# First attention: TensorE's other work between the scores by query and by key, values over three steps, both row copies on ScalarE, half masks

### What does this kernel compute?

```python
# first attention: B = 8 sequences, S = 512 tokens, 16 heads of 8 channels
q, k = apply_rope(q, cos, sin), apply_rope(k, cos, sin)
scores = jnp.einsum('bhqd,bhkd->bhqk', q, k) / jnp.sqrt(8.)
causal = jnp.tril(jnp.ones((S, S), dtype=bool))
scores = jnp.where(causal, scores, -jnp.inf)
probs = jax.nn.softmax(scores, axis=-1)
attn = jnp.einsum('bhqk,bhkd->bhqd', probs, v)
# ... output projection, then a mixture of experts, a second layer's
# attention by a delta rule, and a second mixture of experts
```

### What was edited?

- A mask matmul of z = 1 for the scores by query writes columns 64 to 127 of the diagonal block only; for the scores by key the matmul of z = 0 writes columns 0 to 63 only. The other one of each writes all 128.
- The transposes of the shifts, the values and the transposes to tokens stand before by_key of their step and not behind it.
- The values of two pairs are spread over three steps: key blocks 0, then 1, then 2 and 3 in the first step of the next pair (before: 0, then 1 to 3). The copy of the values on ScalarE moves from step k = 0 to k = 1.
- ScalarE makes both row copies of a pair; VectorE made one of them. The transposes of the shifts now wait for the copies of the pair before, and not of the pair before that.

```diff
--- before.py
+++ after.py
@@ -596,12 +596,14 @@
         @block.tensor
         def _(pe):
             def masks(out, steps, kind, diagonal):
+                some = (slice(0, P), slice(P // 2, P)) if kind == 1 else (slice(0, P // 2), slice(0, P))
                 for c, i in steps:
                     at = c + diagonal(i)
                     for z in range(2):
+                        lo, hi = some[z].start, some[z].stop
                         for h, hh in enumerate(HALVES):
-                            last = nc.tensor.matmul(out[:, h, at:at + P], st["halfb"][hh, 0, z, :],
-                                                    st["halfb"][hh, kind, z, :], start=False, stop=z == 1,
+                            last = nc.tensor.matmul(out[:, h, at + lo:at + hi], st["halfb"][hh, 0, z, :],
+                                                    st["halfb"][hh, kind, z, lo:hi], start=False, stop=z == 1,
                                                     skip_group_check=True)
                 return last
 
@@ -625,7 +627,7 @@
             def turn_shifts(n):
 
                 pe.wait_ge(shift_ready, n + 1)
-                after(pe, rows_ready, 2 * (n - 1))
+                after(pe, rows_ready, 2 * n)
                 for i in range(NB):
                     last = nc.tensor.transpose(rows_ps[0:3 * SHIFT + 2, n % 2, i * P:(i + 1) * P], shift2[n % 2][:, i, :],
                                                st["identb"][:, :])
@@ -673,15 +675,17 @@
                 n, k = g // 3, g % 3
                 if g + 3 * ahead < 3 * n_pairs:
                     by_query(g + 3 * ahead)
-                by_key(g)
                 if k == 0 and n + 1 < n_pairs:
                     turn_shifts(n + 1)
                 if k == 1 and n % 2 == 0 and n >= 2:
                     values(n // 2 - 1, (0,))
                 if k == 2 and n % 2 == 0 and n >= 2:
-                    values(n // 2 - 1, (1, 2, 3))
+                    values(n // 2 - 1, (1,))
+                if k == 0 and n % 2 == 1 and n >= 3:
+                    values(n // 2 - 1, (2, 3))
                 if k == 2 and n % 2 == 1 and n >= 3:
                     by_token(n // 2 - 1)
+                by_key(g)
             values(n_pairs // 2 - 1, range(NB))
             by_token(n_pairs // 2 - 1)
 
@@ -705,12 +709,6 @@
                 v.wait_ge(high_ready, n + 1)
                 nc.vector.tensor_tensor(low, shift[n % 2][:, :, :], high, ALU.subtract).then_inc(shift_ready, 1)
 
-            def copy_rows(n):
-                v.wait_ge(rowsT_done, n + 1)
-                b, p = n // per_seq, n % per_seq
-                nc.vector.tensor_copy(qs[shift_rows[1], b % 2, p, :], rows_ps[shift_rows[1], n % 2, :])\
-                    .then_inc(rows_ready, 1)
-
             def normed(q):
                 v.wait_ge(o_done, q + 1)
                 b, h = q // 4, (q % 4) * 4
@@ -731,15 +729,12 @@
                 for k in range(3):
                     maxima(3 * n + k)
                 split(n)
-            copy_rows(0)
             for g in range(3 * n_pairs):
                 n, k = g // 3, g % 3
                 if g + 3 * ahead < 3 * n_pairs:
                     maxima(g + 3 * ahead)
                     if k == 2:
                         split(n + ahead)
-                if k == 1 and n + 1 < n_pairs:
-                    copy_rows(n + 1)
                 if k == 2 and n % 2 == 1 and n >= 3:
                     normed(n // 2 - 1)
             normed(n_pairs // 2 - 1)
@@ -749,7 +744,8 @@
             def copy_rows(n):
                 a.wait_ge(rowsT_done, n + 1)
                 b, p = n // per_seq, n % per_seq
-                nc.scalar.copy(qs[shift_rows[0], b % 2, p, :], rows_ps[shift_rows[0], n % 2, :]).then_inc(rows_ready, 1)
+                for h in range(2):
+                    nc.scalar.copy(qs[shift_rows[h], b % 2, p, :], rows_ps[shift_rows[h], n % 2, :]).then_inc(rows_ready, 1)
 
             def exps(g):
 
@@ -772,7 +768,7 @@
                 exps(g)
                 if k == 0 and n + 1 < n_pairs:
                     copy_rows(n + 1)
-                if k == 0 and n % 2 == 1 and n >= 3:
+                if k == 1 and n % 2 == 1 and n >= 3:
                     copy_values(n // 2 - 1)
             copy_values(n_pairs // 2 - 1)
```

### What did one profiled run look like?

How to read it: one execution, slowest core, us unless ns; L and a number is a source line. 1 busy time by engine, 2 the same in 40 slices (tenths; PEclk the granted TensorE clock), 3 DMA queues, 4 the chain that set the end, 5 groups by cost and what they waited for, 6 DMA issues and landing times. The chain is left out here.

```text
span 2802.1 us, 44350 instructions
## 1 busy us (share of the span) xinstructions
PE 2046.1 (73%) x15645; PEld 1291.9 (46%) x15645; DVE 1803.4 (64%) x3620; ACT 1189.8 (42%) x2637; POOL 997.6 (36%) x1227
## 2 busy tenths in 40 slices
PE   5488888899999999997665822774346636759990
PEld 2244444355555555553444721543234424438880
DVE  8788887567667667664654544797976649933333
ACT  3366656456556556554411323342123325633330
POOL 4612120455555555553473375000000016733330
PEclk8689999799999999999557955786565657869995
DMA  3311120942244040000015833234232211225543
GB/s 120 100 27 38 33 47 2 267 155 81 90 155 139 17 169 5 1 1 1 29 52 175 277 93 93 52 95 158 91 101 69 61 46 36 48 84 183 182 149 94
DMA packets 208740, 253.25 MB, mean 90 GB/s; under 512 B 80134, under 2 KB 185770, under 8 KB 207178
## 3 DMA queue, kind: packets, MB, share of 16 engines
q1 hardware_dynamic: 173834, 201.69, 24.5%
q0 software_dynamic: 15008, 34.31, 4.0%
q10 hardware_dynamic: 19680, 14.42, 1.6%
HBM read 193.03 MB, written 125.41 MB: 114 GB/s over the span
## 5 line engine op out<-in xcount | busy, mean ns | idle before, releaser
L1104 ACT ACTIVATE a_p<-a_s_ps,a_nmax 128x512 f32<-128x512 f32 (+3 forms) x512 | 266.8, 546 | 98.4 <-DVE a_nmax L1018 98.4
L1018 DVE TENSOR_REDUCE a_nmax<-a_s_ps 128x2 f32<-128x1024 f32 (+3 forms) x256 | 204.8, 821 | 138.5 <-PE a_s_ps L919 133.6
L1076 POOL TENSOR_SCALAR a_p<-a_p,a_rden 128x512 f32<-128x512 f32 (+3 forms) x512 | 262.6, 532 | 12.0 <-DVE a_rden L1025 11.9
L696 DVE TENSOR_REDUCE a_shift<-a_s_ps 128x2 f32<-128x1024 f32 (+3 forms) x256 | 202.0, 819 | 54.8 <-PE a_s_ps L603 53.0
L1115 ACT COPY a_e<-a_pt_ps 128x1024 f32<-128x1024 f32 (+3 forms) x256 | 174.5, 713 | 110.1 <-PE a_pt_ps L932 110.1
L761 ACT ACTIVATE a_e<-a_s_ps 128x1024 f32<-128x1024 f32 (+1 forms) x192 | 166.0, 884 | 110.4 <-PE a_s_ps L603 110.1
L932 PEld LDWEIGHTS a_pt_ps<-ident,a_p 128*128 128x128 f32 x1280 | 147.3, 141 | 126.6 <-issue 67.6
L914 PE MATMUL a_s_ps<-a_kT,a_qT 64*128 64x512 f32 (+3 forms) x1024 | 191.3, 469 | 7.0 <-ACT a_p L1104 2.3
L932 PE MATMUL a_pt_ps<-ident,a_p 128*128 128x128 f32 x1280 | 173.9, 275 | 17.3 <-ACT a_e L1115 17.3
L3143 DVE TENSOR_TENSOR f_act<-f_silu,f_gu 128x256 f32<-128x256 f32 x156 | 65.6, 421 | 167.7 <-ACT f_silu L3122 167.5
L1069 POOL TENSOR_TENSOR a_qT<-a_t 128x512 f32<-128x512 f32 x64 | 81.1, 1268 | 232.3 <-DVE a_t L1011 164.5
(11 more groups left out here) (505 smaller groups left out, 5008.1 us busy)
## 6 DMA issues: line engine op xcount, KB each, us to landing
f_w<-in_wgud SPq DMA_DIRECT2D x39, 768.0 KB, 4.4
l_band<-in_fir_long SPq DMA_DIRECT2D x16, 768.0 KB, 3.9
x_w<-in_w POOLq DMA_DIRECT2D x78, 128.5 KB, 3.7
x_xr<-x_d SPq DMA_DIRECT2D x78, 128.0 KB, 3.7
y_d<-x_yr ACTq DMA_DIRECT2D x78, 128.0 KB, 3.8
parts_d<-p_parts SPq DMA_DIRECT2D x16, 384.0 KB, 2.4
a_qs<-parts_d SPq DMA_DIRECT2D x96, 64.0 KB
a_ks<-parts_d SPq DMA_DIRECT2D x96, 64.0 KB
```

The lines of the kernel that those rows point to most:

```text
L696: last = nc.vector.tensor_reduce(shift[n % 2][:, i, :], bank_of("q", g)[:, :, c:c + (i + 1) * P], AX.X, ALU.max, negate=True)
L1018: last = nc.vector.tensor_reduce(nmax[g % 4][:, 2 * at:2 * at + 2], s_ps[g % 2][:, :, c:c + width(i)], AX.X, ALU.max, negate=True)
L1076: last = nc.gpsimd.tensor_scalar(piece, piece, rden[g % 4][:, 2 * at + h:2 * at + h + 1], 1.0, ALU.mult, ALU.mult)
L1104: last = nc.scalar.activation(p[g % 4][:, h, c:c + width(i)], s_ps[g % 2][:, h, c:c + width(i)], ACT.Exp, bias=nmax[g % 4][:, col], accum_ ...
```

### How long did it take before?

| | |
|---|---|
| median of 3 runs | 2805.53 us (2800.77 to 2808.72) |
| profiled execution | 2803.76 us, span 2802.1 us |
| TensorE matmul busy | 2046.1 us (73%) |
| VectorE busy | 1803.4 us (64%) |
| ScalarE busy | 1189.8 us (42%) |
| mean granted TensorE clock | 0.814 of full speed |

### What was predicted before the run?

It took TensorE and VectorE, both near the limit and starving each other in the first attention, as the bound. 22 + 3 - 2, about 23 us, led from 2805.5 to 2782 us, range 2758 to 2802 us.

### Faster or slower?

The kernel now needs 3.2% more time.

The kernel after takes 2893.32 us (median of 4 runs, 2892.63 to 2900.09), beside 2807.12 us before (4 runs). The ratio is 1.0315 (95% interval 1.029 to 1.034): 3.1% slower, 86 us. The profiled execution took 2893.93 us, its span 2892.3 us. From the first to the last start of the reductions the first attention takes 421.0 us (137.0 to 558.0), and took 340.2 us (135.5 to 475.7). Its last division, the final work of VectorE in it, starts at 578.1 us, and started at 488.2 us: 89.9 us later, where the spans differ by 90.2 us. The loss lies there.

The account below looks back on a forecast made before the run.

Parts of the forecast that it names:

- the token transposes now wait for a copy that ScalarE makes one step later: First attention, TensorE: this wait and shift transposes holding the scores by key together give back 0.03 us a pair, 2 us.
- its way to the other side: ScalarE's two copies in one step plus late values copy block TensorE 0.6 us a pair: 2821 us; chance of slower 0.10.
- The reordering: TensorE's other work fills the wait ahead of the scores by key: 0.35 of 0.7 us idle a pair, 22 us.
- The masks: TensorE's half-width masks in 16 of 32 mask matmuls: only 0.05 us a pair counted, 3 us in all.
- Taking a copy from VectorE: Per pair VectorE loses a 0.43 us copy, ScalarE gains one of 0.58 us, at about 3.9 us still below the others.

### Why was the prediction wrong?

The forecast was a gain of 23 us, 2782 us with a range of 2758 to 2802 us; measured were 2893 us.

**The main cause is the values copy of ScalarE, which came too late for TensorE's new order.** (By the new order is meant that TensorE's other work stands ahead of the scores by key.) The transposes to tokens were put ahead of the scores by key, and the copy they need was put behind a second exponential, with two row copies ahead of that. ScalarE's chain from the first exponential on is 1.02 + 1.18 + 1.02 + 0.58 = 3.80 us; TensorE stood still for 2.36 us of it, once in every two pairs, with the scores by key stuck behind. With that copy moved ahead of the row copies, straight behind the first exponential, and nothing else changed, the kernel took 2817.6 us: 76 of the 86 us came back. The late copy is needed for most of the loss but does not make it alone: put into the kernel before with nothing but the early transposes to tokens, it cost 7 us.

**The step that failed: "the token transposes now wait for a copy that ScalarE makes one step later" was priced at 0.03 us a pair.** It measured 1.15 us a pair (42.4 us of wait in 37 pairs). The sum took ScalarE's load, 3.9 us of a pair of 5.2 us, and concluded that ScalarE stayed below the others. What counted was the length of the chain in ScalarE's fixed order between two points at which TensorE needs it. The prediction named this route as its way to the other side, 2821 us, but with a wait of 0.6 us a pair and no term for the clock.

**The clock was not in the sum at all.** After each wait the granted clock fell from 2.4 to 1.2 GHz for 3 to 7 us. With 36 useless transposes in the kernel after, in the place of the wait, the granted clock of the stage was 0.96 and not 0.79, and the kernel took 2849.0 us: 44 of the 86 us are the clock. The Trainium skill, "TensorE: Matmul & The Clock Gate", section "HAM oscillation — how this bites in real kernels", tells of a kernel whose wait for a DMA in every tile throttles TensorE again each time; the trace here agrees, with 0.50 granted behind each of 18 waits in 250 us, one in 13.6 us.

**The reordering was to bring 22 us, half of TensorE's idle time.** It brought none. With the values copy early and one row copy back on VectorE, but the new order, the values over three steps and the narrow masks kept, the kernel took 2809.7 us, ratio 1.0004 (0.9992 to 1.0015). TensorE's idle time per pair was 0.86 us there, 0.77 us before: its matmuls no longer wait 20.3 us in 250 us for the reductions, but 24.2 us for the exponentials. The ring of three buffers is freed by both in turn. The forecast looked at the one releaser that stood in the list of waits, and took its idle time for gained, where another releaser stood right behind. A third of that idle time was no wait for scores at all: of 35.6 us in 250 us before, 12.8 us are five waits for the split of the maxima, whose cast took 2.91 us each of these five times, beside a fill by GpSimd, and 0.19 us otherwise. Nothing in the change touches these waits, and they were 14.0 us in the kernel just named.

**The masks were to bring 3 us, by 0.05 us less TensorE time a pair.** The masks' time fell by more, from 1.90 us (88.1 us for 1480 matmuls, 32 a pair) to 1.71 us (80.0 us for 1498) in the kernel with the values copy early and one row copy on VectorE, and was worth nothing in the end. In the kernel after the narrower masks did harm: with masks of full width that kernel took 2878.4 us, 15 us less, at a granted clock of 0.88 in place of 0.79.

**Taking a copy from VectorE was right about its load and wrong about its worth.** VectorE waited 62.7 us for scores in 250 us after, and 38.0 us before; it had time for the copy. On ScalarE, in the chain that TensorE waits for, it cost 43 us (2850.7 us with it back on VectorE), and 8 us where the values copy was early.

What stays open: the late values copy and the early transposes alone, put into the kernel before, took 2814.8 us, only 7 us more. There the wait is 1.37 us and the clock stays at 0.95. With the same two moves, one row copy on each engine, and the rest of the change, the wait is 1.73 us, the clock 0.90 and the time 2850.7 us. The traces show where the longer wait comes from: from the first exponential to the copied values ScalarE takes 3.15 us in both, but with the two moves alone TensorE still does the shift transposes (0.42 us, from 399.54 us) beside this chain, which starts at 399.65 us, and in the other kernel it has done them before the chain starts. The 0.36 us by which the waits differ make about 11 us over 31 waits, as an estimate, and low stretches of the clock are 13 in place of 4 in 250 us. Which of the order, the narrow masks and the stricter wait of the shift transposes makes the most of the rest of these 36 us was not separated. What is shown is that without the late copy, and with the row copy back on VectorE, they cost nothing.

### What carries over to other kernels?

Before work is moved to another engine or another place, follow its chain through that engine's fixed order, up to the instruction that waits for it: the length of the chain less the work that the waiting engine can do beside it is the price, whatever the engine's share of busy time says. A wait of TensorE that comes back in every iteration can be paid twice, once as time and once as clock, as the one of 2.36 us was here; a copy that TensorE's next instruction needs goes ahead of copies that have slack. And before a wait is counted as gained, look for what would end it next.

### What did the runs show of the hardware?

- A wait of 2.36 us, once in 13.6 us, brought TensorE from 2.4 to 1.2 GHz for 3 to 7 us each time, 18 times in 250 us (granted clock 0.79 over the stage). With one of 1.73 us, 21 times, there were 13 low stretches (0.90); with one of 1.37 us, 23 times, there were 4 (0.95), three of them next to a wait for the split, and the kernel before has 5 without such a wait.
- The length of the wait is not all of it: with the values copy early, TensorE waited about 1.3 us for the exponentials once in 11 to 12 us, and about every second of these waits was followed by a low stretch of some 3 us (11 stretches, 0.93).
- More work made the kernel faster: 36 transposes of constants in the place of each wait brought 44 us, and mask matmuls of 128 columns in place of 64 brought 15 us with nearly the same wait (2.31 us), as the low stretches were shorter. The Trainium skill, "TensorE: Matmul & The Clock Gate", section "Part 4: PE-mode transpose", says that transposes don't engage the full clock, as they don't count as busy in the same way; the run with 36 bf16 transposes shows 0.96 granted, so here they did hold it.
- A quarter fewer mask columns (64 in place of 128 in half of the matmuls) took 10% off the masks' busy time of TensorE, 1.90 to 1.71 us a pair, at nearly the same granted clock (0.95 and 0.94).
